# Gram products of two samples each, with three masked operations behind them

## The diff under test

One gram product takes two neighbouring samples: 59 weight columns (27, 5 of padding, 27) and 54 moving columns, in one half of the array. A quad has two products where it had four. Their output is a 59 by 54 block whose two diagonal 27 by 27 blocks are wanted. A unit is 8 quads, so a tile has four units. Of each unit, ACT copies columns 0 to 13 for all partitions, and DVE does three masked copies: the even sample's other 13 columns, the odd sample's 14, and the odd sample's other 13. The padding of `feat_t` is cleared at the start, the masks are made of more pieces, and products and layers stand in another order in places.

```diff
+    WAKE_ROWS = 2
-    UQ = 16
+    UQ = 8
+    PAIR = 2 * FP
-        dots = [... [128, UQ, FP], fp32 ... for i in range(2)]
+        dots = [... [128, UQ, PAIR], fp32 ... for i in range(2)]
...
-            if t == TILES - 1:
-                return dots[1][:].rearrange("p a b -> p (a b)")[:, 0:H2]
+            if t >= TILES - 2:
+                return dots[t % 2][:].rearrange("p a b -> p (a b)")[:, 0:H2]
...
             copy_pairs(0)
+            copy_first(1, 0)
             copy_group(12)
-            copy_first(1, 0)
+            copy_first(1, 1)
+            copy_first(1, 2)
             relu1(0)
-            copy_first(1, 1)
+            copy_first(1, 3)
...
+            for t in range(TILES):
+                nc.vector.memset(feat_t[:, t, :, :, NF:FP], 0.0).then_inc(padding_ready, 1)
...
             def fold(t, u):
                 dve.wait_ge(first_copied, t * UNITS + u + 1)
-                nc.vector.copy_predicated(gram[:, u * UQ:(u + 1) * UQ, 0:HALF], second[:],
-                                          dots[u % 2][:, :, KC:NF]).then_inc(folded, 1)
+                rows = gram[:, u * UQ:(u + 1) * UQ]
+                nc.vector.copy_predicated(rows[:, :, 0:HALF], second[:],
+                                          dots[u % 2][:, :, KC:NF]).then_inc(even_folded, 1)
+                dve.wait_ge(even_folded, t * UNITS + u + 1)
+                nc.vector.copy_predicated(rows, odd[:], dots[u % 2][:, :, NF:NF + KC]).then_inc(odd_copied, 1)
+                dve.wait_ge(odd_copied, t * UNITS + u + 1)
+                nc.vector.copy_predicated(rows[:, :, 0:HALF], odd_second[:],
+                                          dots[u % 2][:, :, NF + KC:2 * NF]).then_inc(folded, 1)
...
             copy_pairs(0)
-            fold(1, 0)
+            fold(1, 1)
+            fold(1, 2)
             relu1(0)
-            fold(1, 1)
+            fold(1, 3)
             pack(1)
...
-                for s in range(SG):
-                    last = nc.tensor.matmul(dots[u % 2][s * FP:s * FP + NF, i, 0:NF], feat_t[:, t, q, s, 0:NF],
-                                            feat_t[:, t, q, s, 0:NF], start=True, stop=True)
+                for s in range(0, SG, 2):
+                    two = feat_t[:, t, q, s:s + 2]
+                    last = nc.tensor.matmul(dots[u % 2][s * FP:s * FP + FP + NF, i, 0:2 * NF],
+                                            two.rearrange("d s f -> d (s f)")[:, 0:FP + NF], two[:, :, 0:NF],
+                                            start=True, stop=True)
...
             for q in range(NQ):
                 gram_quad(0, q)
-                if q in (10, 14, 18, 22):
-                    layer1_bottom(0, [(q - 10) // 4])
...
             turn_group(11)
+            layer1_bottom(0, range(O1))
...
                 gram_quad(1, q)
-                beside_gram(0, q - 6)
-                if q == 30:
+                beside_gram(0, q - 4)
+                if q == 12:
                     turn_group(12)
...
-            wake(WAKE_LAST, across[1][:])
+            wake(WAKE_ROWS, across[1][:])
             turn_group(19)
...
             for q in range(NQ):
                 gram_quad(3, q)
-                if q in (4, 10, 16, 22):
-                    layer2(2, [(q - 4) // 6])
             layer1_bottom(3, range(O1))
+            layer2(2, range(O1))
             turn_pairs(3, 0)
```

More of the change, by code:

```diff
@@ L102, in dlrm_tower_kernel @@
         second = sb("second", [128, UQ, HALF], i32)
+        odd = sb("odd", [128, UQ, KC], i32)
+        odd_second = sb("odd_second", [128, UQ, HALF], i32)
         row_int = sb("row_int", [RP, CHUNKS], i32)
@@ L121, in dlrm_tower_kernel @@
         turn = [ctx.enter_context(nc.psum_tensor(f"turn{i}", [128, BANK], fp32)) for i in range(2)]
-        dots = [ctx.enter_context(nc.psum_tensor(f"dots{i}", [128, UQ, FP], fp32)) for i in range(2)]
+        dots = [ctx.enter_context(nc.psum_tensor(f"dots{i}", [128, UQ, PAIR], fp32)) for i in range(2)]
         across = [ctx.enter_context(nc.psum_tensor(f"across{i}", [128, BANK], fp32)) for i in range(2)]
@@ L144, in dlrm_tower_kernel @@
         dots_clear = sem("dots_clear")
+        padding_ready = sem("padding_ready")
         rest_ready = sem("rest_ready")
@@ L155, in dlrm_tower_kernel @@
         folded = sem("folded")
+        even_folded = sem("even_folded")
+        odd_copied = sem("odd_copied")
         pairs_ready = sem("pairs_ready")
@@ L312, in _ @@
             copy_group(8)
+            copy_first(0, 0)
             copy_group(9)
-            copy_first(0, 0)
+            copy_first(0, 1)
+            copy_first(0, 2)
             copy_group(10)
-            copy_first(0, 1)
+            copy_first(0, 3)
             copy_group(11)
             copy_pairs(0)
+            copy_first(1, 0)
             copy_group(12)
-            copy_first(1, 0)
+            copy_first(1, 1)
+            copy_first(1, 2)
             relu1(0)
-            copy_first(1, 1)
+            copy_first(1, 3)
             copy_group(13)
@@ L327, in _ @@
             copy_pairs(1)
+            copy_first(2, 0)
             copy_group(15)
-            copy_first(2, 0)
+            copy_first(2, 1)
+            copy_first(2, 2)
             relu1(1)
-            copy_first(2, 1)
+            copy_first(2, 3)
             copy_group(16)
@@ L338, in _ @@
             copy_group(19)
-            copy_first(3, 0)
-            copy_first(3, 1)
+            for u in range(UNITS):
+                copy_first(3, u)
             copy_pairs(3)
@@ L387, in _ @@
             dve.wait_ge(mask_quadrant, 1)
-            for s in range(1, SG):
-                nc.vector.tensor_copy(second[s * FP:(s + 1) * FP], second[0:FP]).then_inc(mask_ready, 1)
-            dve.wait_ge(mask_ready, SG - 1)
+            nc.vector.memset(odd[:], 0).then_inc(mask_ready, 1)
+            nc.vector.memset(odd_second[:], 0).then_inc(mask_ready, 1)
+            nc.vector.tensor_copy(second[2 * FP:3 * FP], second[0:FP]).then_inc(mask_ready, 1)
+            dve.wait_ge(mask_ready, 3)
+            for s in range(1, SG, 2):
+                nc.vector.memset(second[s * FP:(s + 1) * FP], 0).then_inc(mask_ready, 1)
+                nc.vector.memset(odd[s * FP:(s + 1) * FP], 1).then_inc(mask_ready, 1)
+                nc.vector.tensor_copy(odd_second[s * FP:(s + 1) * FP], second[0:FP]).then_inc(mask_ready, 1)
+            dve.wait_ge(mask_ready, 9)
             def fold(t, u):
                 dve.wait_ge(first_copied, t * UNITS + u + 1)
-                nc.vector.copy_predicated(gram[:, u * UQ:(u + 1) * UQ, 0:HALF], second[:],
-                                          dots[u % 2][:, :, KC:NF]).then_inc(folded, 1)
+                rows = gram[:, u * UQ:(u + 1) * UQ]
[6 more added lines that the diff above has]
+                                          dots[u % 2][:, :, NF + KC:2 * NF]).then_inc(folded, 1)
             def head_add(t):
@@ L433, in _ @@
             dve.wait_ge(tower_in, TOWER)
-            fold(0, 0)
-            fold(0, 1)
+            for u in range(UNITS):
+                fold(0, u)
             pack(0)
+            fold(1, 0)
             copy_pairs(0)
-            fold(1, 0)
+            fold(1, 1)
+            fold(1, 2)
             relu1(0)
-            fold(1, 1)
+            fold(1, 3)
             pack(1)
@@ L445, in _ @@
             head_sum(0)
+            fold(2, 0)
             copy_pairs(1)
-            fold(2, 0)
+            fold(2, 1)
+            fold(2, 2)
             relu1(1)
-            fold(2, 1)
+            fold(2, 3)
             pack(2)
@@ L455, in _ @@
             relu1(2)
-            fold(3, 0)
-            head_add(2)
-            fold(3, 1)
+            for u in range(UNITS):
+                fold(3, u)
             pack(3)
             copy_pairs(3)
+            head_add(2)
             head_sum(2)
@@ L521, in turn_pairs @@
                 pe.wait_ge(packed_ready, 2 * t + 1 if c == 0 else 2 * t + 2)
-                if c == 1 and t > 0:
+                if c == 1 and 0 < t < TILES - 1:
                     pe.wait_ge(h2_ready, t)
@@ L559, in layer2 @@
             def layer2(t, chunks):
+                if t == TILES - 2:
+                    pe.wait_ge(folded, TILES * UNITS - 1)
                 for c in chunks:
@@ L609, in _ @@
             pe.wait_ge(dots_clear, 2)
+            pe.wait_ge(padding_ready, TILES)
             pe.wait_ge(group_copied, NG)
@@ L615, in _ @@
                     turn_group(8)
-                if q == 7:
+                if q == 8:
                     turn_group(9)
-                if q in (10, 14, 18, 22):
-                    layer1_bottom(0, [(q - 10) // 4])
                 if q == 26:
```

## The computation

```python
e = jnp.stack([tbl_0[ids[:, 0]], ..., tbl_25[ids[:, 25]]], axis=1)
all_emb = jnp.concatenate([bottom_output[:, None, :], e], axis=1)   # 512 x 27 x 128
gram = jnp.einsum('bfd,bgd->bfg', all_emb, all_emb)
z = gram[:, _TRIU_I, _TRIU_J]                                       # 351 pairs
h = jnp.concatenate([z, r_bottom_output], axis=1)
h = jnp.maximum(h @ W_top1 + b_top1, 0.0)                           # 479 -> 512
h = jnp.maximum(h @ W_top2 + b_top2, 0.0)                           # 512 -> 256
y = h @ W_top3
```

## Where the time went without the edit

| what | value |
|---|---|
| time, median of 3 runs | 115.44 us (115.29 to 117.51) |
| profiled execution | 115.36 us, span 113.5 us |
| PE busy | 104.7 us (92%), 1494 matmul records |
| DVE busy | 64.3 us (57%) |
| ACT busy | 38.1 us (34%) |
| POOL busy | 68.7 us (61%) |
| chain that ended last | PE 86%, DVE 6%, issue 3%, ACT 3% |
| of it gram products (PE dots L514) | 11% |

### Its profile

How to read it: one execution, slowest core, us unless ns; L and a number is a source line. 1 busy time by engine, 2 the same in 40 slices (tenths; PEclk the granted TensorE clock), 3 DMA queues, 4 the chain that set the end, 5 groups by cost and what they waited for, 6 DMA issues and landing times.

```text
span 113.5 us, 3429 instructions
## 1 busy us (share of the span) xinstructions
PE 104.7 (92%) x1494; PEld 64.9 (57%) x1499; DVE 64.3 (57%) x148; ACT 38.1 (34%) x61; POOL 68.7 (61%) x78
## 2 busy tenths in 40 slices
PE   5988999999999999999979959979999989997991
PEld 2123445454545444545457737858778979666880
DVE  5199999999797969898001061036311772016522
ACT  5402507171707060806093530083023415311020
POOL 6767777777677777777777777776777600000000
PEclk9999999999999999999999999999999999999999
DMA  2889783757474659993112211211121100000000
GB/s 29 217 214 406 259 326 79 296 121 276 108 264 123 258 87 346 251 302 87 51 46 61 65 53 46 72 49 52 46 74 51 52 23 0 6 0 6 0 6 1
DMA packets 7345, 13.64 MB, mean 120 GB/s; under 512 B 2531, under 2 KB 3303, under 8 KB 7330
## 3 DMA queue, kind: packets, MB, share of 16 engines
q1 hardware_dynamic: 5154, 8.96, 25.8%
q0 software_dynamic: 2176, 4.46, 13.8%
HBM read 13.41 MB, written 0.00 MB: 118 GB/s over the span
## 4 chain that ended last, share of the span: by engine, by line
PE 86%; DVE 6%; issue 3%; ACT 3%; DVEq 0%; ACTq 0%
PE acc L477 39%; PE acc L549 12%; PE dots L514 11%; PE turn L505 7%; PE across L566 5%; PE acc L539 3%; PE turn L592 2%; DVE onehot L365 2%; PE across L525 2%; PE dots L566 2%; PE across L592 1%; DVE rest L374 1%; ACT feat_t L266 1%; DVE gram L395 1%; ACT pairs_t L310 1%
## 5 line engine op out<-in xcount | busy, mean ns | idle before, releaser
L248 POOL DMA_INDIRECT raw<-in_tbl,ids_all x68 | 66.7, 982 | 21.0 <-issue 20.4
L365 DVE TENSOR_SCALAR onehot<-ids_half,row_no 128x512 bf16<-128x512 f16 x72 | 22.7, 386 | 5.2 <-ACT ids_half L262 2.6
L273 ACT COPY feat_t<-turn 128x512 f32<-128x512 f32 (+1 forms) x20 | 18.1, 936 | 15.1 <-PE turn L505 15.1
L266 ACT COPY feat_t<-acc 128x512 f32<-128x512 f32 x9 | 9.6, 1062 | 29.3 <-PE acc L477 29.3
L395 DVE COPY_PREDICATED gram<-second,dots 128x208 f32<-128x208 int32 x8 | 3.3, 410 | 25.5 <-ACT gram L282 25.5
L477 PE MATMUL acc<-onehot,rest 128*128 128x512 bf16 x70 | 16.8, 379 | 0.8 <-DVE rest L374 0.7
L477 PE MATMUL acc<-onehot,table 128*128 128x512 bf16 x70 | 17.0, 380 | 0.3 <-DVE onehot L365 0.2
L514 PE MATMUL dots<-feat_t 128*27 128x27 f32 x1024 | 15.4, 192 | 2.0 <-issue 1.2
L477 PE MATMUL acc<-onehot,low 128*128 128x512 bf16 x71 | 17.0, 379 | 0.1
L549 PE MATMUL acc<-pairs_t,w_pairs 126*128 126x128 f32 x96 | 16.0, 295 | 0.5 <-ACT pairs_t L310 0.4
L514 PEld LDWEIGHTS dots<-feat_t 128*27 128x27 f32 x1024 | 11.3, 104 | 8.4 <-issue 4.4
(11 more groups left out here) (50 smaller groups left out, 54.9 us busy)
## 6 DMA issues: line engine op xcount, KB each, us to landing
table<-in_tbl SPq DMA_DIRECT2D x8, 512.0 KB, 3.8
ids_row<-in_ids_t SPq DMA_DIRECT2D x8, 256.0 KB, 4.2
raw<-in_tbl,ids_all POOLq DMA_INDIRECT x68, 3.5
w_pairs<-in_w_pairs SPq DMA_DIRECT2D x1, 756.0 KB
table<-in_tbl SPq DMA_DIRECT2D x2, 256.0 KB, 2.6
w<-in_W_top SPq DMA_DIRECT2D x1, 512.0 KB
bottom_t<-in_r_t SPq DMA_DIRECT2D x1, 256.0 KB, 9.8
w_bottom<-in_w_bottom SPq DMA_DIRECT2D x1, 256.0 KB
```

Of the source, the lines that this page charges most:

```text
L248: nc.gpsimd.indirect_dma_start(out=raw[:, t, f - 1, :], out_offset=None, in_=tables[i], in_offset=bass.IndirectOffsetOnAxis(ap=ids_all[:, ...
L266: nc.scalar.copy(feat_t[:, :, :, :, NGF + x].rearrange("d t q s -> d t s q"), acc[x % 2][:].rearrange("d (t s q) -> d t s q", t=TILES, s=S ...
L273: nc.scalar.copy(feat_t[:, t, :, :, fs[0]:fs[-1] + 1].rearrange("d q s f -> d f s q"), turn[k % 2][:, 0:len(fs) * TB].rearrange("d (f s q) ...
L365: nc.vector.tensor_scalar(onehot[x % 2][:, c, :], ids_half[x % 2][:], row_no[:, c:c + 1], None, ALU.is_equal).then_inc(onehot_ready, 1)
```

## Timing with the edit

The edit cost 1.6% of the run time.

The changed kernel takes 116.99 us (median of 8 runs, 116.89 to 117.49) beside 115.37 us for the kernel before in the same session: 1.0165 times as long, 95% interval 1.0141 to 1.0188.

The account below looks back on a forecast made before the run. PE was taken to bound the kernel wherever gram products run. Products +2.4, tile 1 hand-over -2.3, tile 3 -0.6, tile 0 -0.8, wake product -0.2, padding +0.2: -1.3 us, so 114.0 us, range 111.7 to 117.6.

Parts of the forecast that it names:

- where the products count: Gram products in tiles 1 and 2, where PE has no slack: about 40 ns a quad more, some 1.2 us each.
- 2.3 us given back at the end of tile 1: PE's stand from 74.28 to 76.62 goes, with the turn at quad 12 and ACT's first unit copy ahead: 2.3 us.
- Tile 3, 0.6 us less: First product to turn of pairs: four fold-paced units, then layer 2 in the pack wait, 6.4 us for 7.0.
- Tile 0, 0.8 us less: In tile 0 the dense layer leaves the interleave, worth about 0.8 us.
- The padding, 0.2 us: Clearing the padding was to cost 0.2 us.
- a wake product less, 0.2 us back: One wake product less was to give 0.2 us.
- The strongest way to the slower side: Halves of the array don't overlap: a quad takes 190 ns, kernel about 127 us; slower overall got 0.18.

## Afterwards

### Why the prediction was wrong

The forecast was 114.0 us, 1.3 us faster; the kernel became 1.6 us slower: a small change, on the other side of none.

**Main cause of the outcome: the 59 weight columns.** The two halves of the array do work side by side, as forecast (in the trace records start in pairs 7 ns apart, a pair every 54 ns), but one record in a half takes 54 ns, so a quad costs PE 108 ns where four products of 27 columns cost 55 in short stretches. With the weights cut from 59 to 33 columns and nothing else changed (27 columns moving in both) a quad went from 108 to 65 ns, the products' busy time from 19.7 to 14.5 us and the kernel from 116.56 to 113.37 us; 0.5 us of that lies ahead of the products, in the first lookup. With half of the moving columns left out and the 59 weights kept, a quad stayed at 108 ns, and the kernel's 0.4 us less is within the noise. The step of a strip, from the start of one record to the next, thus follows the weight columns: 27.5 ns for 27 (four strips abreast, 55 ns a quad), 32.5 for 33, 54 for 59, that is about 0.83 ns a column and 5 ns. The cause is the length of a weight load, or of the output's rows, which change with it; the runs don't part these two, and the load is the reading argued for. The Trainium skill, "TensorE: Matmul & The Clock Gate", section "LDWEIGHTS (loading the stationary operand)", puts a load at its columns divided by 1.2, in ns: 22.5, 27.5 and 49 ns as an estimate. The traces agree but for about 5 ns on top.

**The step that failed first: where the products count.** The prediction priced a record by its 54 moving columns, 47 ns, a quad at 95 to 100 ns and so at 40 ns more than before. It charged this in tiles 1 and 2 alone, 1.2 us each; in tiles 0 and 3 the folds (ACT's copy and the three masked copies of a unit, which free its bank) were to set the pace, and the products cost nothing. The price came out near by luck. With 59 weight columns, 27 and 54 moving columns gave the same step, so the moving columns did not set it, but the two counts are close. A quad of before was put at about 60 ns and took 55 in a short stretch, so that 108 ns are 53 more; in the long stretches of the kernel before it cost more (72 records in 0.81 us at the end of tile 3, 8.7 ns from start to start, 70 ns a quad), and over all 128 quads the products' busy time grew by 5.0 us, 39 ns a quad. The count failed: tiles 1 and 2 grew by 1.75 and 1.65 us of products, and tiles 0 and 3 by 0.86 and 0.81, while PE waited for folds there only 1.0 us in all. So 5.0 us came in, where 2.4 were charged.

**The step that failed hardest: 2.3 us given back at the end of tile 1.** At that hand-over PE was to stand still for want of a copy by ACT, until the new order gave the time back. The 2.3 us were read from a gap between PE entries in the chain that ended last. A chain that goes over ACT and DVE says only that these ended last; PE worked on through 1.5 us of it. PE's own waits gave 0.8 us, and the kernel before with that order alone came out about 0.7 us faster (ratio 0.9938, 0.9891 to 0.9985). In the changed kernel the tile took 0.50 us more, where the sum of the prediction had 1.1 less.

**Tile 3, 0.6 us less: it took 0.13 us more** (7.16 for 7.03 us). Four units paced by folds, and the dense work that was to lie in the wait behind them, were put at 6.4 us. The units took 4.34 us and the dense work 2.82, one behind the other: PE stood still for 0.44 us of it, so it set the pace more than the folds did. The masked copies were sized rightly: 0.9 us a unit was forecast, and three of 0.29 us were measured; a whole fold took 1.28 us. With one masked copy in place of three the kernel took 115.89 us, tile 3 6.51 us and tile 0 8.01 (8.63 in the changed kernel): the folds are the second cause, 1.1 us.

**Tile 0, 0.8 us less: 0.44 us.** The direction held by luck. A dense layer out of the interleave was to give 0.8 us; PE's work beside the products fell by 0.51 us, and the products grew by 0.86. What made the stretch shorter is that a wait of 1.22 us went, told of below, which the forecast did not have, while a wait for a fold brought 0.52 us.

**The padding, 0.2 us, and a wake product less, 0.2 us back.** The first one-hot operation started at 5.48 us where it had started at 5.26, as forecast. The stretch with the wake product became 0.07 us shorter, as PE then waited 0.2 us for ACT's copy of the last group. But the first gram product came 0.71 us later in the profiled execution. The rest of that is in the first lookup (PE's groups from 5 to 12.5 us, one line from the kernel before and one from the changed kernel):

```profile
L477 PE MATMUL acc<-onehot,table 128*128 128x512 bf16 x9 | 2.5, 383 | 0.2 <-DVE onehot L365 0.2
```

```profile
L508 PE MATMUL acc<-onehot,table 128*128 128x512 bf16 x8 | 3.6, 628 | 0.1
```

In the changed kernel these products start 0.43 us apart up to about 10 us and 0.22 us apart behind that; in the kernel before it is 0.22 us from the first dense ones on. The traces' records of the granted clock begin, at full level, at 10.03 and at 5.58 us, and what lies ahead of the first record stands in the rows as 1.00. So the first 4 us of the lookup most likely ran at the lower level, 1.2 GHz, in the changed kernel and not in the kernel before. The change need not be the reason: with 33 weight columns and the same kernel up to the first gram product, these products start 0.22 us apart and the gram products began at 57.94 us, for 58.58 in the changed kernel. Some of the 1.6 us may thus be the lookup's and not the products'; from the first gram product on, the changed kernel's profiled execution is 1.4 us longer.

**Not seen: 1.2 us of PE's waits that the profile puts down to nothing.** The kernel before has one such wait among its products, at 65.46 us in tile 0; the changed kernel, with 2468 instructions for 3429, has none, and that gave it time that was not forecast; with four products a quad put back there were two, 2.1 us. A transfer of 16 KB in the queue for instructions lies within 2 us ahead of each; the changed kernel has such transfers too, 8 for 12, and no such wait. That PE had run out of instructions is argued from this, and no run isolates it.

The strongest way to the slower side was named as halves that don't overlap, at 127 us (its terms add up to 128). They overlap. The time came out slower by a smaller, nearer way: the same overlap, with a step of a strip twice as long, charged in four tiles and not in two, and a give-back a third as large.

### What to carry to other kernels

Price a small matmul by its weight columns as well as its moving columns, and take the larger, before merging two into one. Here 59 weight columns set 54 ns under 27 or 54 moving columns, and under 128 weight columns an fp32 record took 112 ns with 128 moving columns and 216 with 256. A product of two samples doubles both, computes four blocks to use two, and halves the strips that work abreast, so fewer records bought nothing here. Read a stall of an engine from its own waits or timeline, not from a gap in the chain that ended last. And when work is taken from the busiest engine, look for what paces it next: with half the products left out, 5.7 us of PE work gave 3.2 us of time, in part because folds stood behind them (2.1 us of waits for 1.0).

### What the runs showed of the hardware

Two strips of half an array, and four of a quarter, each took records side by side. Four strips of 27 weight columns took a record in 27.5 ns each, that is 6.9 ns from record to record over a short stretch, where one fp32 record over the whole array of 128 columns took 112 ns. The Trainium skill, "TensorE: Matmul & The Clock Gate", section "Wait — 56ns, not 53.3ns?", says that start-to-start never drops below about 25 ns. From record to record across strips the traces show less, and the measurement decides; within one strip the step was 27.5 ns or more.

Quick products went with a lower clock in one kernel. With four products a quad put back, and folds of three copies, PE was busy 0.71 of 1.91 us in the profiled execution, and the granted clock then stood at 0.50, the 1.2 GHz level, in the next 3.30 us that were looked at. Eight dense records took 2.01 us there, 1.09 in the changed kernel. All four executions of that kernel had the same mean granted clock, 0.985.
